# A graph layer with an expert layer: twelve of sixteen strips sorted by expert through DRAM, second reading laid out with columns on partitions

### Which function is being tuned?

```python
def gnn(H, A, W):
    d = jnp.sum(A, axis=1) ** (-0.5)
    return relu((d[:, None] * A * d[None, :]) @ H @ W)
def ffn(xf, router_w, router_b, W1, b1, W2, b2):
    idx = argmax(xf @ router_w.T + router_b, axis=-1)       # one expert for each row
    h = relu(einsum('nd,ndh->nh', xf, W1[idx]) + b1[idx])
    return relu(einsum('nh,nhd->nd', h, W2[idx]) + b2[idx])
x = x + gnn(layernorm(x), adj, W)                            # adj is 8192 x 8192
x = x + ffn(layernorm(x), ...)
```

### What does the change do?

Twelve strips (`NR`) now run only message, flip, route and `rank` during the second phase; their normalised rows stay in SBUF, where `raw` was. `rank` counts the rows of each expert with products with a triangular matrix of ones. `place_rows` turns the counts into a position for each row, so that every expert's rows begin at a tile of 128. GpSimd scatters the rows to DRAM with 48 indirect DMAs of 128 rows of 512 B. Then 20 groups of four tiles are read back in order; each tile is multiplied by one expert's weights, which SyncE fetches by an index that it reads from SBUF, and the results go to DRAM. After the last group GpSimd gathers them with 48 indirect DMAs, and VectorE adds them. The other four strips keep the old way; the last two are computed in it after the last piece. The second reading takes its pieces of 512 KB from a second copy of the matrix laid out with columns on partitions (the host stores `adj_t`, and `pack` with each expert's weights), so VectorE's transposes of that phase go. Row numbers within a strip are laid out with four consecutive rows on each partition, so x and out take one DMA a strip instead of four.

```diff
-    SLOTS2 = 13
-    BANKS1, BANKS2 = 6, 4
+    SLOTS2 = 10
...
+    NR = 12
+    BLOCKS = NR * B
+    TILES = BLOCKS + E - 1
+    TG = 4
+    GROUPS = -(-TILES // TG)
+    PACKED = HID + D + 1
...
+    phase2 = [(s, t, h) for s in order2 for t in range(STRIPS) if not kept(s, t) for h in range(2)]
...
+    at = -8
+    for n in range(NR):
+        at = max(ready[n], at + 8)
+        step(at, "message", n)
+        step(at + 4, "flip", n)
+        step(at + 5, "route", n)
+        step(at + 7, "rank", n)
+    step(at + 7, "place")
+    at += 14
+    for n in range(NR, STRIPS - 2):
+        at = max(ready[n], at)
+        step(at, "message", n)
+        step(at + 4, "flip", n)
+        step(at + 5, "route", n)
+        step(at + 8, "choose", n)
         for c in range(QUARTERS):
-            steps_at.setdefault(start[n] + STEP[4], []).append(("experts", n, c))
-    end = len(phase2) - 1
-    assert start[-1] == end and start[-2] + STEP[3] < end
-    for i in [i for i in steps_at if i >= start[-2] + STEP[4]]:
-        del steps_at[i]
+            step(at + 9, "experts", n, c)
+        step(at + 10, "emit", n)
+        at += 11
+    FIRST_GROUP = at + 1
+    for k in range(GROUPS + 2):
+        step(min(end, FIRST_GROUP + k), "group", k)
     m, n = STRIPS - 2, STRIPS - 1
-    steps_at[end] = [("experts", m, 0), ("message", n), ("experts", m, 1), ("flip", n), ("experts", m, 2),
-                     ("route", n), ("experts", m, 3), ("choose", n), ("emit", m)]
-    steps_at[end] += [("experts", n, c) for c in range(QUARTERS)] + [("emit", n)]
-    steps_at[start[-2] + STEP[0]] = [("emit", m - 1), ("message", m)]
+    at = max(ready[m], at + 2)
+    assert at + 8 < end
+    step(at, "message", m)
+    step(at + 4, "flip", m)
+    step(at + 5, "route", m)
+    step(at + 8, "choose", m)
+    steps_at.setdefault(end, []).extend([
+        ("experts", m, 0), ("message", n), ("experts", m, 1), ("flip", n), ("experts", m, 2),
+        ("route", n), ("experts", m, 3), ("choose", n), ("emit", m)])
+    steps_at[end] += [("experts", n, c) for c in range(QUARTERS)]
+    steps_at[end] += [("add", k) for k in range(4)] + [("emit", n)] + [("add", k) for k in range(4, NR)]
...
-    out_v = out.rearrange("(q a b t r) f -> q t a r b f", q=QS, a=A, b=B, t=TQ, r=SQ)
+    x_v = x.rearrange("(s p b) f -> s p b f", s=STRIPS, b=B)
+    out_v = out.rearrange("(s p b) f -> s p b f", s=STRIPS, b=B)
+    y_rows = nc.dram_tensor("y_rows", (GROUPS * TG * P, D), F32, kind="Internal").ap()
+    z_rows = nc.dram_tensor("z_rows", (GROUPS * TG * P, D), F32, kind="Internal").ap()
+    y_rows_v, z_rows_v = (v.rearrange("(g k p) f -> g p k f", k=TG, p=P) for v in (y_rows, z_rows))
...
+            def load_piece(p):
+                s, t, h = p
+                if slot_free[p] > 0:
+                    sp.wait_ge(piece_used, slot_free[p])
+                sp.dma_start(slot(p), adj_t[s, t, h]).then_inc(piece_in[slot_of[p][1]], 16)
+            def load_group(k):
+                if k == 0:
+                    sp.wait_ge(f_tile_experts, 1)
+                if k >= 3:
+                    sp.wait_ge(r_o, k - 2)
+                for j in range(TG):
+                    e = sp.value_load(tile_expert[0:1, TG * k + j:TG * k + j + 1], min_val=0, max_val=E - 1)
+                    sp.dma_start(weights[(TG * k + j) % WEIGHTS],
+                                 pack[bass.ds(e, 1)].rearrange("o p f -> (o p) f")).then_inc(weights_in[k % 3], 16)
+                if k == 0:
+                    sp.wait_ge(rows_sorted, 16 * BLOCKS)
+                if k >= 2:
+                    sp.wait_ge(r_turned, k - 1)
+                sp.dma_start(y_tile[k % 2].rearrange("p (k f) -> p k f", k=TG), y_rows_v[k])\
+                    .then_inc(tile_in[k % 2], 16)
+            def store_group(k):
+                sp.wait_ge(r_res, k + 1)
+                sp.dma_start(z_rows_v[k], res[k % 2].rearrange("p (k f) -> p k f", k=TG))\
+                    .then_inc(res_out[k % 2], 16)
+            def group_traffic(j):
+                if 0 <= j < GROUPS:
+                    load_group(j)
+                if 0 <= j - 3 < GROUPS:
+                    store_group(j - 3)
+            for i, p in enumerate(phase2):
+                load_piece(p)
+                group_traffic(i - FIRST_GROUP - 3)
+            for j in range(end - FIRST_GROUP - 2, GROUPS + 3):
+                group_traffic(j)
...
+            zeros = y_all[NR - 1]
+            pool.wait_ge(raw_by_act, ACT_GROUPS * len(chunks1))
...
+            for k in range(GROUPS):
+                pool.dma_start(y_rows_v[k], zeros.rearrange("p (k f) -> p k f", k=TG)).then_inc(zeroed, 16)
+            for n in range(NR + 1):
+                load_x(STRIPS + n + 1, ffn[n + 1])
+            pool.wait_ge(zeroed, 16 * GROUPS)
+            pool.wait_ge(f_placed, 1)
+            for j in range(BLOCKS):
+                n, b = j // B, j % B
+                pool.indirect_dma_start(out=y_rows, out_offset=bass.IndirectOffsetOnAxis(ap=pos[:, j:j + 1], axis=0),
+                                        in_=y_all[n][:, D * b:D * b + D], in_offset=None).then_inc(rows_sorted, 16)
+                if j == BLOCKS // 2:
+                    load_x(STRIPS + NR + 2, ffn[NR + 2])
+            def store(n):
+                pool.wait_ge(f_res, n - NR + 1)
+                pool.dma_start(out_v[ffn[n]], x1[:, n % 2, :, :]).then_inc(stored[n % 2], 16)
...
+                store(n)
+            load_x(STRIPS + NR + 3, ffn[NR + 3])
             for i in range(2):
-                pool.wait_ge(stored[i], STRIPS // 2 * A * 16)
+                pool.wait_ge(res_out[i], 16 * len(range(i, GROUPS, 2)))
+            for j in range(BLOCKS):
+                n, b = j // B, j % B
+                pool.indirect_dma_start(out=y_all[n][:, D * b:D * b + D], out_offset=None, in_=z_rows,
+                                        in_offset=bass.IndirectOffsetOnAxis(ap=pos[:, j:j + 1], axis=0))\
+                    .then_inc(rows_back[n], 16)
+            for n in range(STRIPS - 2, STRIPS):
+                store(n)
+            for i in range(2):
+                pool.wait_ge(stored[i], (STRIPS - NR) // 2 * 16)
...
+            def group(k):
+                if k < GROUPS:
+                    act.wait_ge(r_turned, k + 1)
+                    if k >= 2:
+                        act.wait_ge(r_z, k - 1)
+                    nc.scalar.activation(y_tile_t[k % 2], rt[:, :], ACT.Copy).then_inc(r_t, 1)
+                if 0 <= k - 1 < GROUPS:
+                    act.wait_ge(r_z, k)
+                    if k == 1:
+                        act.wait_ge(f_tile_experts, 2)
+                    if k - 1 >= 2:
+                        act.wait_ge(r_o, k - 2)
+                    for j in range(TG):
+                        w = weights[(TG * (k - 1) + j) % WEIGHTS]
+                        ins = nc.scalar.activation(hid_r[(k - 1) % 2][0:HID, P * j:P * j + P],
+                                                   rz[0:HID, P * j:P * j + P], ACT.Relu, bias=w[0:HID, HID + D:PACKED])
+                    ins.then_inc(r_hid, 1)
...
+            def rank(n):
+                dve.wait_ge(f_rank_made, n + 1)
+                chain(nc.vector.tensor_tensor(ranks, pm[:, 0:B * E].rearrange("p (b e) -> p b e", b=B),
+                                              run.unsqueeze(1).broadcast_to((P, B, E)), ALU.add))
+                chain(nc.vector.tensor_tensor(run, run, pm[:, B * E:B * E + E], ALU.add))
+                chain(nc.vector.tensor_tensor(ranks, ranks, onehot_all[:, n, :, :], ALU.mult))
+                nc.vector.tensor_reduce(rank_all[:, B * n:B * n + B], ranks, AX.X, ALU.add).then_inc(f_ranked, 1)
+            def place_rows():
+                dve.wait_ge(f_ranked, NR)
+                full_e = scratch[:, 0:E * BLOCKS].rearrange("p (e k) -> p e k", e=E)
+                chain(nc.vector.tensor_tensor(full_e, run.unsqueeze(2).broadcast_to((P, E, BLOCKS)),
+                                              full.unsqueeze(1).broadcast_to((P, E, BLOCKS)), ALU.is_gt))
+                chain(nc.vector.tensor_reduce(taken, full_e, AX.X, ALU.add))
+                upto_e = scratch[:, 0:E * E].rearrange("p (e f) -> p e f", e=E)
+                chain(nc.vector.tensor_tensor(upto_e, upto, taken.unsqueeze(1).broadcast_to((P, E, E)), ALU.mult))
+                chain(nc.vector.tensor_reduce(last_tile, upto_e, AX.X, ALU.add))
+                chain(nc.vector.tensor_tensor(base, last_tile, taken, ALU.subtract))
+                mine = scratch[:, 0:BLOCKS * E].rearrange("p (n b e) -> p n b e", n=NR, b=B)
+                chain(nc.vector.tensor_tensor(mine, onehot_all,
+                                              base.unsqueeze(1).unsqueeze(1).broadcast_to((P, NR, B, E)), ALU.mult))
+                chain(nc.vector.tensor_reduce(chosen, mine.rearrange("p n b e -> p (n b) e"), AX.X, ALU.add))
+                nc.vector.scalar_tensor_tensor(pos, chosen, float(P), rank_all, ALU.mult, ALU.add)\
```

(205 more changed lines are left out.)

106 lines of the change are left out of this document (51 added, 55 removed).

### What does the profiler show before the change?

One profiled execution on the slowest core, in us unless ns is written; L12 is line 12 of the kernel. 1 busy time (PEld: TensorE's weight loads), 2 busy tenths in 40 slices (PEclk: granted clock), 3 DMA queues, 4 the chain that ended last, 5 costly groups with the idle time before them and its releaser, 6 DMA issues.

```text
span 1388.2 us, 13366 instructions
## 1 busy us (share of the span) xinstructions
PE 1191.0 (86%) x3826; PEld 603.2 (43%) x3826; DVE 1015.8 (73%) x1381; ACT 736.1 (53%) x3172; POOL 112.7 (8%) x217
## 2 busy tenths in 40 slices
PE   0111674799989999999999999999999999999997
PEld 0000231244334444444444444555555555555555
DVE  3776578778978898898897936766677667576744
ACT  6888777788777696685576602222222222222223
POOL 1000000000000000000000001111111111111111
PEclk9956787999989999999999999999999999999999
DMA  9999998999999999887877967655555365555200
GB/s 348 374 400 395 369 356 348 370 370 363 373 339 347 359 355 351 293 341 284 326 281 281 356 279 266 257 198 197 197 197 197 137 258 197 197 197 198 76 16 16
DMA packets 32297, 383.75 MB, mean 276 GB/s; under 512 B 6152, under 2 KB 6368, under 8 KB 9696
## 3 DMA queue, kind: packets, MB, share of 16 engines
q1 hardware_dynamic: 25344, 369.11, 69.8%
q0 software_dynamic: 6528, 13.69, 3.3%
q10 hardware_dynamic: 352, 0.10, 0.0%
HBM read 378.69 MB, written 4.19 MB: 276 GB/s over the span
## 4 chain that ended last, share of the span: by engine, by line
PE 70%; DMA 13%; DVE 11%; ACT 4%; issue 1%; POOL 0%; DVEq 0%; SPq 0%; ACTq 0%
PE bank L605 50%; DMA raw<-in_adj 12%; PE bank L667 8%; PE bank L683 8%; DVE turned L468 4%; ACT discard L365 4%; DVE part L493 3%; DMA turned<-in_L_ffn_W 2%; DVE g L468 1%; PE bank L633 1%; DVE prod L468 1%; PE bank L647 1%; DVE xs L453 1%; PE bank L641 1%; PE bank L692 0%
## 5 line engine op out<-in xcount | busy, mean ns | idle before, releaser
L605 PE MATMUL bank<-turned,g 128*128 128x512 f32 x1644 | 743.4, 600 | 29.8 <-DVE turned L468 29.1
L365 ACT ACTIVATE discard<-raw 128x256 bf16<-128x256 f32 x1408 | 563.0, 402 | 66.4 <-DMA raw<-in_adj 65.7
L468 DVE STREAM_TRANSPOSE turned<-raw 128x1024 f32<-128x1024 f32 x411 | 479.1, 1213 | 11.7 <-DMA raw<-in_adj 6.9
L605 PEld LDWEIGHTS bank<-turned,g 128*128 128x128 f32 x1644 | 308.5, 192 | 391.8 <-issue 342.4
L365 ACT ACTIVATION_READ_ACCUMULATOR discard<-raw 128x1 f32 x1408 | 264.9, 188 | 0.0
L493 DVE TENSOR_REDUCE part<-raw 128x5 f32<-128x1280 f32 x128 | 187.0, 1466 | 92.0 <-DMA raw<-in_adj 91.9
L556 DVE SCALAR_TENSOR_TENSOR turned<-turned 128x512 f32<-128x512 f32 x128 | 96.0, 751 | 130.2 <-ACT turned L418 129.5
L683 PEld LDWEIGHTS bank<-turned 128*128 128x128 f32 x1024 | 129.1, 192 | 38.3 <-issue 38.0
L418 ACT ACTIVATE turned<-bank,b_t 128x512 f32<-128x512 f32 x128 | 87.9, 687 | 108.9 <-PE bank L667 108.9
L683 PE MATMUL bank<-turned 128*128 128x128 f32 x1024 | 131.7, 277 | 0.0
L303 POOL DMA_DIRECT2D xs<-in_x x128 | 70.3, 556 | 717.6 <-DVE g L475 713.4
(11 more groups left out here) (73 smaller groups left out, 446.8 us busy)
## 6 DMA issues: line engine op xcount, KB each, us to landing
raw<-in_adj SPq DMA_DIRECT2D x176, 2048.0 KB, 8.5
xs<-in_x POOLq DMA_DIRECT2D x128, 64.0 KB, 5.4
out<-turned POOLq DMA_DIRECT2D x64, 64.0 KB, 6.3
turned<-in_L_ffn_W POOLq DMA_DIRECT2D x2, 512.0 KB, 17.9
w_sb<-in_L_gnn_W ACTq DMA_DIRECT2D x1, 64.0 KB
turned<-in_L_ffn_b POOLq DMA_DIRECT2D x3, 16.0 KB, 6.9
rw_nat<-in_L_ffn_router_w ACTq DMA_DIRECT2D x1, 16.0 KB
b_nat<-in_L_ffn_b ACTq DMA_DIRECT2D x1, 4.0 KB
```

The source lines that it names most:

```text
L365: nc.scalar.activation(discard[:, k % 2, :], raw[:, n % RAW, i, :], ACT.Copy, accum_out=part[:, s % 2, i, 2 * q + h:2 * q + h + 1])\
L468: nc.vector.transpose(dst, src[:, :, :, p[1] % TQ, :]).then_inc(piece_turned, 1)
L605: ins = nc.tensor.matmul(bank[:, :], g[:, t, HB * h + b, :], slot(p)[:, b, :], start=(b == 0 and p in opens), stop=(b == HB - 1 and p in c ...
```

### How long did it take before?

| what | value |
|---|---|
| time, median of 3 | 1383.56 us (1383.48 to 1386.05) |
| profiled execution: time / span | 1390.01 us / 1388.2 us |
| TensorE (PE) busy | 1191.0 us, 86% |
| VectorE (DVE) busy | 1015.8 us, 73% |
| ScalarE (ACT) busy | 736.1 us, 53% |
| GpSimd (POOL) busy | 112.7 us, 8% |
| moved by DMA | 383.75 MB, mean 276 GB/s |
| chain that ended last | PE 70%, DMA 13%, DVE 11%, ACT 4% |

### Faster or slower?

Slower: a run takes 3.0% more time than it did.

The changed kernel took 1427.57 us (median of 4, 1422.53 to 1431.08) against 1383.52 us before (1383.44 to 1386.05): 1.0303 times as long, 95% interval 1.0281 to 1.0324, 44 us slower. The forecast was 1263 us.

What follows compares the result with a forecast made beforehand. TensorE was taken as the bound of the second phase; 150 us net less on it gave about 1234 us. With about 20 us for the end and perhaps 8 us for delayed x, it predicted 1263 us, between 1232 and 1325.

Steps and rivals of the forecast that it cites:

- Experts of twelve strips, 195 us off TensorE: Second phase: the change removes the experts of twelve strips from TensorE, 16.2 us a strip, about 195 us.
- 20 groups cost 54 us, as TensorE's work: Second phase: each added group costs TensorE 2.7 us of transposes and products, 54 us together.
- The forecast's sentence on the other side: SyncE's queue: reads with weight loads at 2 us, indirect DMAs at 2.5 us, would give about 1400 us; slower 0.04.
- The wait of 21 us for the expert weights goes: Second phase: TensorE's 21 us wait for expert weights disappears, since they are needed much later.
- GpSimd's stores of zeros to DRAM delay its load of x by 8 us: Second phase's first steps: set-up and zeroing on GpSimd delay x by perhaps 8 us.
- Ranking the rows adds 12 us: Second phase: ranking adds about 12 us to TensorE's work.
- An indirect DMA costs 1.3 us: GpSimd: an indirect issue estimated at 1.3 us, so scatters take 62 us and gathers about 62 us.
- The gathers put the end 20 us further behind TensorE's: Kernel's end: gathers start after the last group and, with the last store, end about 20 us behind TensorE.
- The first phase is unchanged: First phase: the change leaves it as it was, with no time gained or lost.

### Why was the prediction wrong?

The forecast was faster by 120 us; the kernel became 44 us slower. **The main cause is the order of the loads in SyncE's queue.** SyncE issues, for each group of four tiles, four weight loads whose expert numbers it reads from SBUF, and behind them the load of the group's rows. The weight loads wait until TensorE has finished its step before, since that frees their buffers. So products, register reads, weight issues and the rows' latency ran one after another, 12.5 us a group, where TensorE needed at its full clock 2.7 us for the group and 1.7 us for the piece (four records of 0.43 us of the layer's large product) that stands between two groups. The groups' stretch took 230 us (from the first transposes at 1123 to the last outputs at 1353). Issuing the rows ahead of the weights, with every instruction kept, gave back 99 us, and made the kernel 4% faster than before the change.

Point by point:

- *Experts of twelve strips, 195 us off TensorE*: right in kind, too large by about 14 us. The records show the old way for four strips alone, and from 865 to 1122 us TensorE was full at full clock. But the 16.2 us a strip were added up from the busy times of several groups of records, and neighbouring records overlap: in the kernel before the five costliest groups of TensorE's records from 900 us on sum to 483.5 us, where the engine was busy for 479.2 us with all its work. In the chain of waits the experts of one strip stand without anything between them, from 1067.13 to 1082.17 us in the changed kernel, 15.0 us, and as long in the kernel before (1273.77 to 1288.81):

```profile
1067.13 0.32 PE bank L983
1067.44 2.96 PE bank L958 x6
...
1079.44 2.73 PE bank L974 x24
1082.17 0.43 PE bank L844
```

- *20 groups cost 54 us, as TensorE's work*: this is the step that failed. It priced the new work by the engine's busy time and asked of no buffer who frees it and what stands behind that wait in the queue. With 38 us of pieces between them the groups were to take 92 us and took 230: 138 of the 165 us between forecast and result. As TensorE's work at its full clock the price was right, 2.75 us a group; that nothing else sets the pace was wrong. The forecast's sentence on the other side did name this queue and a stretch of 200 us, but through 2 us for each read with its load, as a mere price; a read takes 0.27 us, read and weight load 1.10 us, and a kernel without the reads (each tile gets a fixed expert's weights) was still at 1359.7 us. The dependence was the cause, the price only a part.
- *TensorE's clock*: not in the sum. TensorE held 1.00 (2.4 GHz) before the groups; in them, with a pause in every round, it had 0.65 on average, between its two levels of 1.2 and 2.4 GHz. With five unused products put into each pause of the changed kernel it was granted 1.00, and the kernel took 1392.9 us: 35 us of the loss are the clock's, a consequence of the waits. The Trainium skill, "TensorE: Matmul & The Clock Gate", Part 1, says "the default state is throttled, and activity releases the throttle"; here the extra products raised the granted clock from 0.65 to 1.00.
- *The wait of 21 us for the expert weights goes*: mis-sized. It was read from the chain of waits; in the same stretch TensorE multiplied pieces, and its own wait for these weights in the kernel before was 3.4 us. This took about 18 us off the gain.

```profile
PE bank L667 <- DMA turned<-in_L_ffn_W: 3.4, 1, 3.4
```

- *GpSimd's stores of zeros to DRAM delay its load of x by 8 us*: right in kind, too small. TensorE's hole was 17.6 us; with x issued ahead of the zeros the kernel took 13 us less.
- *Ranking the rows adds 12 us*: too large. In the timeline a strip's ranking products stand between 834.46 and 834.72 us, 0.26 us, so some 3 us for twelve strips.
- *An indirect DMA costs 1.3 us*: right, by luck, for no row stood behind this estimate: 48 gathers ran from 1357.2 to 1418.4 us, 1.3 us each.
- *The gathers put the end 20 us further behind TensorE's*: 33 us from TensorE's last product (1396.6) to the end of the span (1429.3), against 7 us before (1381.4 to 1388.2): 26 us more. They start only when all results are in DRAM.
- *The first phase is unchanged*: not quite. Its last product and the wait behind it ended at 817.7 us, in the kernel before at 829.7 us. This gain of 12 us was not taken apart; x arriving in one DMA for a strip instead of four may have a part in it. In the experiments' traces, with the same first phase, it ended 2 to 7 us earlier still, so the size of this gain is known only to that.

Against the forecast these sizes give 14 + 138 + 18 + 10 + 6 us more and 9 + 12 us less, 165 us in all, which is what the forecast missed; single sizes are good to a few us.

With the rows' load first, x first and the weights at fixed addresses (the kernel then leaves out each tile's own expert) it took 1298.8 us, still 36 us above the forecast. The 18 us of the weights' wait and the 14 us of the experts were never there to be gained, the tail keeps its 6 us, and the groups' stretch, where most rows now land 5 to 6 us after their issue, is 109 us (1107.5 to 1216.6) against the forecast 92, 17 us more; the shorter first phase and the cheap ranking take part of this back. No run splits these parts.

### What carries over to other kernels?

When work moves from an engine to a path through DRAM, write down for one round which signal lets each transfer start and which transfers stand behind it in the same queue; the round costs the length of that circle, not the engine's share. Loads whose buffer is free early go ahead of loads whose buffer is free late. And a piece in the chain of waits is idle time of an engine only where that engine's own waits show it: two of the sizes here, 21 and 41 us, were 3.4 and 17.6. Busy times of several groups of records are not to be added either, since neighbouring records overlap.

### What did the runs show of the hardware?

- Reading an expert number from SBUF into a SyncE register took 0.27 us (TENSOR_LOAD, median of 76 between 1100 and 1350 us), and read, address arithmetic and the issue of a weight load together 1.10 us, against 0.47 us for an issue with a fixed address. The Trainium skill, "DMA: Bandwidth & Descriptors", section "Latency and other measured facts", gives about 600 ns as the floor of a `tensor_load`; the instruction's own record in the trace has less than half of that.
- An indirect DMA of 128 rows of 512 B kept GpSimd for 0.95 us (0.97 us in the scatter, medians of 48), and one came every 1.3 us; a plain DMA took 0.55 us.
- Filling pauses with useless products made a kernel 35 us faster: at a granted clock of 1.00 instead of 0.65 the products on the chain took 2.75 instead of 4.98 us a round.
- Rows of 256 KB landed some 3.1 us after issue at a DMA share of 0.37, and mostly 5 to 6 us after it at 0.84.
